# Eight quarters instead of four in one turn of TensorE's loop, in the edge passes of a graph network

## The edit

TensorE's loop runs over eight quarters a turn. The first four quarters stand ahead of the loop as before, and the last three behind it. Loop turns go from 92 to 46 a pass; the head of a turn, where two quarters' control words are loaded, comes every eighth quarter. The loops of the other engines keep four quarters a turn.

```diff
@@ -1054,12 +1054,12 @@
                 held = step(0, 0, [], scatters=False)
                 for t in range(1, 4):
                     held = step(t, t, held)
-                with eng.Fori(1, Q // 4) as i:
+                with eng.Fori(0, (Q - 4) // 8) as i:
                     held = None
-                    for c in range(4):
-                        held = step(i * 4 + c, c, held)
+                    for c in range(8):
+                        held = step(i * 8 + (c + 4), c % 4, held)
                 held = None
-                for t in range(Q // 4 * 4, Q):
+                for t in range((Q - 4) // 8 * 8 + 4, Q):
                     held = step(t, t % 4, held)
                 step(Q, Q % 4, held, gathers=False)
```

## The computation

```python
# message net, three layers
m = relu(concat([x[src], x[dst], ew]) @ edge_W[l] + edge_b[l])
agg = segment_sum(m, dst, num_segments=n)
x = relu(concat([x, agg]) @ node_W[l] + node_b[l])
# relation net: one table of nodes for each of 8 edge types
msgs = einsum('nd,rdo->rno', h0, W_rel)[etypes, src]
agg = segment_sum(msgs, dst, num_segments=n_nodes)
# mean net, two layers
agg = segment_sum(h[src], dst, num_segments=n) * inv_deg[:, None]
h = relu(agg @ Wl + b + h @ Wr)
```

## Baseline

| | |
|---|---|
| median of 3 runs | 13607.72 us (13596.84 to 13614.53) |
| the profiled execution | 13518.01 us, span 13516.2 us |
| TensorE busy | 11116.6 us (82%) |
| VectorE busy | 10913.7 us (81%) |
| ScalarE busy | 5219.0 us (39%) |
| granted TensorE clock, mean | 0.948 |
| message net's gather matmuls (L1080) | 1601.2 to 4312.2 us |
| relation net's gather matmuls (L1138) | 4663.2 to 5882.1 us |
| mean net's gather matmuls (L1138) | 5924.4 to 7184.7 us |
| instruction fetch queues | 38 and 50 packets, 0.62 and 0.41 MB |
| positions (L958), from issue to landing | 2.9 us |

### Profiler output for the unedited kernel

How to read it: one execution, slowest core, us unless ns; L and a number is a source line. 1 busy time by engine, 2 the same in 40 slices (tenths; PEclk the granted TensorE clock), 3 DMA queues, 4 the chain that set the end, 5 groups by cost and what they waited for, 6 DMA issues and landing times. The chain is left out here.

```text
span 13516.2 us, 456920 instructions
## 1 busy us (share of the span) xinstructions
PE 11116.6 (82%) x106911; PEld 9874.1 (73%) x106912; DVE 10913.7 (81%) x40164; ACT 5219.0 (39%) x19100; POOL 2412.2 (18%) x7659
## 2 busy tenths in 40 slices
PE   3555499899898699976664879999998779999998
PEld 3444388788787599965453339999997338999998
DVE  6555499688687388876564999999997999999998
ACT  1000122222222122235452328875453237875454
POOL 2777100000000000001110001112221001222222
PEclk9999999899898599989896999999998999999999
DMA  1111377344243011123231554432221554432222
GB/s 54 53 53 50 95 236 235 104 122 121 79 123 92 10 40 40 40 55 81 67 83 49 148 138 116 115 93 73 70 73 48 140 144 114 115 99 73 70 73 61
DMA packets 1206834, 1232.86 MB, mean 91 GB/s; under 512 B 218351, under 2 KB 1042800, under 8 KB 1206106
## 3 DMA queue, kind: packets, MB, share of 16 engines
q1 hardware_dynamic: 1180954, 1228.47, 32.9%
q0 software_dynamic: 25792, 3.35, 0.2%
HBM read 1115.06 MB, written 116.16 MB: 91 GB/s over the span
## 5 line engine op out<-in xcount | busy, mean ns | idle before, releaser
L993 DVE TENSOR_SCALAR hot<-iota_row,place 128x128 f32<-128x128 f16 (+1 forms) x9000 | 1816.7, 268 | 172.8 <-PE acc L1092 149.3
L1711 ACT ACTIVATE msgs<-G,share 128x64 f32<-128x64 f32 x6000 | 1390.0, 314 | 1351.1 <-PE G L1725 1351.1
L985 DVE TENSOR_SCALAR hotT<-idx,iota_col 128x512 bf16<-128x512 f16 x4500 | 1321.7, 351 | 603.4 <-PE G L1138 562.9
L1725 PE MATMUL G<-u_b,hotT 128*128 x12000 | 1591.7, 276 | 50.3 <-DVE hotT L1659 50.3
L1735 PE MATMUL S<-msgs,hot 128*128 128x128 f32 x12000 | 1586.3, 275 | 0.0
L1157 ACT CAST msgs<-G 128x384 bf16<-128x384 f32 x2250 | 1023.2, 479 | 1447.0 <-PE G L1138 1441.1
L1725 PEld LDWEIGHTS G<-u_b,hotT 128*128 128x128 f32 x12000 | 1467.0, 193 | 51.1 <-issue 51.1
L1735 PEld LDWEIGHTS S<-msgs,hot 128*128 128x128 f32 x12000 | 1462.3, 192 | 0.0
L1080 PE MATMUL G<-table_m,hotT 128*128 x9000 | 1311.0, 248 | 150.7 <-issue 137.6
L1110 ACT ACTIVATE msgs<-sums 128x128 f32<-128x128 f32 x2250 | 699.4, 311 | 1824.2 <-DVE sums L1102 1544.0
L1547 ACT ACTIVATE msgs<-G,msgs 128x64 f32<-128x64 f32 x6000 | 1310.8, 332 | 30.7 <-issue 21.1
(11 more groups left out here) (323 smaller groups left out, 19843.4 us busy)
## 6 DMA issues: line engine op xcount, KB each, us to landing
idx<-pos_rows SPq DMA_DIRECT2D x6375, 128.0 KB, 2.9
hotT<-hots_d SPq DMA_DIRECT2D x750, 256.0 KB
hots_d<-hotT SPq DMA_DIRECT2D x375, 256.0 KB, 3.4
key_b<-key_rows SPq DMA_DIRECT2D x62, 416.0 KB
ty_b<-type_rows SPq DMA_DIRECT2D x62, 416.0 KB
rows<-rel_rows SPq DMA_DIRECT2D x1500, 6.0 KB
ew_now<-ew_rows_d SPq DMA_DIRECT2D x1125, 3.0 KB
sorted_d<-recs,place POOLq DMA_INDIRECT x806
```

What stands on the lines that cost most here:

```text
L985: op = eng.tensor_scalar(hotT[:, c % deep, n], idx[:, c, r], p.col[:, first:first + 1], None, ALU.is_equal)
L993: op = eng.tensor_scalar(hot[:, c % 2, q], p.row16[:], place[:, c % 2, q:q + 1], None, ALU.is_equal)
L1711: op = eng.activation(msgs[:, c % 2, 2 + j // HEADS, j % HEADS * D:(j % HEADS + 1) * D], G[c % 2][1][:, j * D:(j + 1) * D], ACT.Copy, scal ...
L1725: mm = eng.matmul(G[c % 2][b][:, k * W:(k + 1) * W], hotT[:, c % 2, q * P:(q + 1) * P], table[:, ds(dst_at(at, q, 24 * W), W)], start=True ...
```

## Expected

TensorE's loop turns were taken to hold up all edge passes but the first message pass. Savings of 59 + 76 + 10 = 145 us, less 10 us given back, from 13607.72 us gave 13472 us, range 13415 to 13550.

## Timing with the edit

Change in run time: -1.1%.

The changed kernel takes 13454.78 us (13451.01 to 13458.67, three runs) against 13607.72 before: the ratio is 0.9892, 95% interval 0.9873 to 0.9911, 153 us less.

The account below looks back on a forecast made before the run.

Parts of the forecast that it names:

- The gap belongs to TensorE and goes with the turn: Message passes 2 and 3, mean passes: longer quarter spacing at turns is TensorE's, about 0.64 and 0.83 us a turn.
- A removed turn takes branch and repeated load with it: TensorE's loop, six edge passes: turns fall from 92 to 46 a pass, each removing a branch and repeated control-word load.
- First message pass: nothing: First message pass: VectorE also writes gather one-hots and runs back to back, TensorE's gap is slack, so no gain.
- Message passes two and three: 59 us: Message passes 2 and 3: 46 removed turns each, about 0.64 us apiece, save 59 us; VectorE should follow.
- Mean passes: 76 us: Two mean passes: 46 removed turns each at 0.83 us, read as TensorE's registers and branch, save 76 us.
- Relation pass: 10 us: Relation pass: half of 19.5 us of idle gaps in issue saved, 10 us; queued gather matmuls hide the rest.
- 10 us given back by the other engines' turns: VectorE's, ScalarE's and GpSimd's turns, every four quarters, now show where TensorE's covered them; 10 us taken off the saving.
- The way to slower: a body too long for where TensorE keeps its instructions: Six passes: doubled body waits 2.9 us for a fetch each turn, 800 us, giving about 14260 us; chance of slower 0.05.

## Looking back

### Why the prediction was right

The main cause of the measured gain (13607.7 to 13454.8 us) is that TensorE's sequencer, the part that issues its instructions, issues no matmul while it turns the loop, and half of the turns are gone. A turn takes 32 + 211 + 78 ns for count, branch and index, and 259 ns for a second quarter's control words; with the spaces between these rows the sequencer needs 1.15 us there instead of 0.50 in an ordinary quarter. Where TensorE sets the pace these 0.65 us stand open as a gap. Six passes lost 46 turns each, and the stretches with them got 139 us shorter in two pairs of traces (138.7 and 139.7). The interval of the measured gain, 121 to 173 us, holds these 139 us. Where the other 14 us of the 153 lie isn't shown: the sorting and the attention net, which the change doesn't touch, differed by 98 and 24 us between two executions of one and the same kernel.

- **The gap belongs to TensorE and goes with the turn.** Right. Doubling the quarters of a turn once more gained 65.7 us in the message and mean nets, where half of the first gain is 66.5. An added outer loop of 46 turns a pass, with no load added but a dearer index at the inner turns, made the kernel 192 us slower than before.
- **A removed turn takes branch and repeated load with it.** Right, and the parts can now in part be told apart: with the double load put back in mid-turn, 27 of the 139 us were lost, a fifth. The load alone takes 259 ns more in the sequencer, and 0.16 us each in message passes two and three and 0.12 in the mean passes. That matmuls already queued hide the rest is argued. With load and branch together, at a turn's head, the load's share can be larger; no run took it away there.
- **First message pass: nothing.** Right: 842.6 us before, 842.8 after. VectorE is busy 839 us of it, before and after. TensorE's gaps (0.41 us at a turn) were slack there.
- **Message passes two and three: 59 us.** Measured 61. VectorE had time to follow, as its 1.9 us of work in quarters of 2.0 us said.
- **Mean passes: 76 us.** Measured 72, or 0.78 us for each turn where one interval of the first mean pass had read 0.83 for both. The two passes differ: the first went from 603.3 to 561.4 us, 0.91 us for each removed turn, and the second from 592.1 to 561.8, 0.66. In the first mean pass of the kernel before, the sequencer's turn took 1.31 us where it took 1.15 in every other pass but the relation pass (1.17); with eight quarters it is 1.15 there too. So 76 came close because one interval stood near the mean of the two; what lengthened the turns of that pass isn't shown. The view blamed VectorE's one-hot for the long wait. It was right to go by the spacing of the quarters and the end of that one-hot in comparison with an ordinary quarter: with only TensorE's loop changed, the waits under that label went from 107 us to 53 in the first of these passes.
- **Relation pass: 10 us.** Measured 6 (7 in the second pair of traces). The gaps before its gathers did fall by 10 us, from 19.1 to 8.8, but the pass as a whole gave only part of it; what took the rest isn't shown.
- **10 us given back by the other engines' turns.** It wasn't seen, and it had been taken off without a row for it. The terms 59 + 76 + 10 = 145 missed by 6, the deduction made 135, and the passes gave 139; the two errors nearly cancel, which is luck. Ordinary mean-pass quarters at places where the other loops turn alone stayed at about 1.42 us.
- **The way to slower: a body too long for where TensorE keeps its instructions.** It didn't happen with eight quarters: the instruction queue moved 6 blocks during the whole relation pass, against 5 before. It exists all the same: with sixteen the relation pass fetched 207 blocks, nine a turn, its branches took 3583 ns instead of 211, and the pass grew by 149 us, which ate the 66 us won elsewhere and made the kernel 13556.6 us. The forecast priced a fetch at 2.9 us, the landing time of another kind of transfer. It was 149 / 23 = 6.5 us a turn. 3.4 us of it are the longer branch. The rest is later in the turn: further gaps (one of 1.41 us behind the first matmuls, while a block was on its way), and a mean granted clock of 0.95 instead of 1.00 in that pass; how it divides isn't shown.

The Trainium skill, page "Runtime: NRT & Kernel Launch", section "Instruction fetch mechanics", states that TensorE has 128 KiB for instructions, refilled in blocks of 16 KiB. The traces agree with it: nine blocks of 16.4 KB a turn is 147 KB for the body that missed, more than 128 KiB (131 KB), and a body half as long was kept. The same section of the Trainium skill states that a taken branch whose target isn't in the current window of two pages waits for a fetch. The long branches of the body that missed agree with such a wait. A window of two doesn't agree: the body of eight quarters is an estimated four and a half blocks, half of the nine, and it was turned 46 times with 6 blocks fetched. There the measurement decides.

The Trainium skill, page "Advanced Engine Details and Errata", section "Control Flow Timing", gives about 108 ns for a compare-and-branch. Here it took 211 ns in the median, and the measurement decides.

### What to carry to other kernels

Look for the price of a loop turn in the spacing of equal steps: one interval in four that is longer, with a gap before its first matmul. It is worth removing only where that engine sets the pace and has no queue left to hide it, and then the sum is simply turns removed times the extra interval (here 0.66 to 0.91 us, by pass). Read that interval in each pass by itself. Lengthen the body only while it stays resident: watch the instruction queue's blocks per turn and the duration of the branch, pass by pass, because a total can hide one pass that overflows behind others that gain.

### What the runs showed of the hardware that had not been expected

Turns don't add up singly. In the relation pass a removed turn was worth 6 / 46 = 0.13 us: the sequencer needs 0.66 us more at a turn there (1.17 instead of 0.51), but a gap of only 0.2 us opens before the gathers. With the eight quarters made by an inner loop of two turns, that gap was 0.37 us at an inner turn, whose index had become dearer, and 0.83 where the outer loop turned right behind it: 0.46 us for the outer turn alone. That kernel's relation pass was 38 us longer than before, and its first message pass, where a single turn cost nothing, 23 us.

In the mean passes a quarter is hardly sensitive to TensorE's clock. In the kernel with sixteen quarters a turn, stretches of one mean pass (busy us of each engine, then the granted clock):

```profile
6214.30:6217.80 3.50, 1.77 (x32) 1.44 (x32) 2.00 (x11) 1.72 (x4) 0.38 (x2) 1.00 0.33 91
6217.80:6222.00 4.20, 3.90 (x48) 3.31 (x48) 2.64 (x14) 2.54 (x6) 0.56 (x3) 0.59 0.27 70
```

and the quarters' first gathers there:

```profile
6217.88 0.33 PE L1138 MATMUL G<-wide_s,hotT 128*128 x2 [0.53 <-DVE hotT L985]
...
6219.27 0.49 PE L1138 MATMUL G<-wide_s,hotT 128*128 x2 [0.21 <-DVE hotT L985]
...
6220.69 0.49 PE L1138 MATMUL G<-wide_s,hotT 128*128 x2
...
6222.10 0.33 PE L1138 MATMUL G<-wide_s,hotT 128*128 x2
```

At a mean granted clock of 0.59, most of it at the lower of the two levels (1.2 GHz), two gathers take 0.49 us instead of 0.33 and the gap before them shrinks from 0.53 to nothing, but the quarters still start 1.39, 1.42 and 1.41 us apart. So the array waits for something else there, and the trace of the kernel before shows what: in a mean pass the sequencer's register rows follow one another with spaces of at most 0.11 us, and one round of them is as long as a quarter (index rows of two quarters at 6804.51 and 6805.93 us, 1.41 us apart). The load of four control words is 0.33 us of that round. No run here took those words away.
